# Self attention's query, key and value projections as three products of two-byte halves

## The chip, the cores and the metric

The kernel runs on one core of a Trainium2 chip. The metric is device time in microseconds (us), the median of several executions. Of the kernel before there are three: 1341.65, 1341.66 and 1341.92 us.

## The reference

The input `x` has 8 batches of 64 tokens of 512 numbers. Three layers are added to it one after the other: a cross attention to 1601 context rows, a self attention with relative distances, and a low-rank causal attention followed by a mixture of experts. The change is in the self attention, which is fed with the normalised rows (16 heads of 32 numbers; S is 64, M is 512):

```python
q = heads(hidden_states @ Wq + bq)
k = heads(hidden_states @ Wk + bk)
v = heads(hidden_states @ Wv + bv)
scores = jnp.einsum('bhqd,bhkd->bhqk', q, k)
pos_emb = dist_emb[pos_l - pos_r + M - 1]
rel_q = jnp.einsum('bhld,lrd->bhlr', q, pos_emb)
rel_k = jnp.einsum('bhrd,lrd->bhlr', k, pos_emb)
scores = (scores + rel_q + rel_k) / jnp.sqrt(D)
probs = jax.nn.softmax(scores, axis=-1)
```

The context of each head is then `probs @ v`, projected, added to the input and normalised. Each of the three projections multiplies 512 tokens by 512 numbers with a matrix of 512 by 512.

## The kernel before, in words

The program is a row of blocks, and at the end of each block all engines meet: query projection, cross attention (to about 800 us of the span), `project_stage` (the queries, keys, values and distance terms of the self attention, to about 883 us), `self_attention`, `low_rank_stage`, `causal_attention` and `experts`. Every engine has its own written order of instructions and waits on semaphores; no planner changes it.

`project_stage` (L887) runs like this.

- SyncE (SP) issues the loads of the three weight matrices, 1 MB each, in the order w2q, w2k, w2v, and then two loads of the distance embedding `emb` (L945 to L947). GpSimd (POOL) issues the load of the bias rows (L958).
- VectorE (DVE) finishes the normalisation and writes the rows `h` (L1059). TensorE (PE) turns them, 16 transposes (L867) in four groups, and DVE copies each group out of PSUM as `hT` in float32 (L1063).
- PE makes the query product and then the key product, each 16 matmuls of 128x128 by 128x512 in float32 (`pe_product`, L874; the trace has two records for each such matmul, so 32).
- Each of the four chunks of queries is split in two halves of float16: ScalarE (ACT) writes the high half (L1035) and DVE the low one, the rest (L1068). Both also write a padded copy by head, `qz` (ACT L1039, DVE L1073, four each). The keys go the same way (L1045, L1079), with two padded copies each, `kp`, which lie in the buffer `kz` (L1049, L1084). The distance embedding is split on ACT (L1031) and DVE (L1065) before that.
- PE then makes the distance terms, 24 jobs, each a sum over the three products low x high, high x low, high x high (L988 for the 16 of queries, L1000 for the 8 of keys). Jobs 0 to 3 wait for the low half of a chunk of keys, since they reuse its PSUM bank; from job 8 on, a job waits until the bank of the job eight before it is copied out.
- ACT copies out the even jobs, DVE the odd ones (`staged`, L1022 and L1025). Those of the 16 query jobs go to eight slots of `staging`, from where SP stores each one to DRAM in their order (L950); a slot is used again once its store has landed. When all have landed, SP loads them back turned by one place a row (L940): 4 loads in two groups. Key jobs are copied straight to `k_rel`.
- PE makes the value product last (L874 again), waiting for the copies of the last jobs. DVE adds two rows of constants (L1091, L1092), adds the bias to each quarter of the values (L1095), and writes the padded values `vz` (L1097, L1100).

In `self_attention` POOL adds the distance terms of batches 0 to 3 and DVE those of batches 4 to 7 (L1274); DVE waits for the second group of loads before it starts. Only then come DVE's additions to the scores (L1405), its maxima (L1408), the subtraction on POOL (L1358), the exponential on ACT (L1366), PE's transposes (L1297) and outputs (L1309), and the projection.

Of the kernel before, what the change touches and what calls it, by code (L numbers as in the profile page):

```python
# [11 lines left out]
F16 = mybir.dt.float16  # L12
# [3 lines left out]
ALU = mybir.AluOpType  # L16
# [3 lines left out]
P = 128  # L20
B, S, D = 8, 64, 512
T = B * S
# [864 lines left out]
def project_stage(nc, io, keep):  # L887


    with ExitStack() as ctx:  # L890
# [5 lines left out]

        hT, w2v, staging = sb("hT", [P, NK, T]), sb("w2v", [P, NK, D]), sb("staging", [P, 8, D])

# [17 lines left out]
        rows_in = sem("rows_in")  # L916
        weights_in = [sem(f"weights_in{n}") for n in range(3)]
        dve_done, h_ready = map(sem, ("dve_done", "h_ready"))
        hT_ps, hT_ready, k_ps, q_ps, v_ps, hi_ready = map(
# [8 lines left out]
        with nc.Block() as block:  # L928
# [32 lines left out]
            def _(pe):  # L961
                pe.wait_ge(h_ready, NT)
                for k in range(NK):
                    pe_transposes(nc, h, ps[:, k, :], k, ident).then_inc(hT_ps, 1)
                pe.wait_ge(weights_in[0], 16)
                pe.wait_ge(hT_ready, NK)
                for c in range(NK):
                    pe_product(nc, ps[:, 4 + c, :], lambda k: w2q[:, k, c * P:(c + 1) * P],
                               lambda k: hT[:, k, :], NK).then_inc(q_ps, 1)
                pe.wait_ge(weights_in[1], 16)  # L970
                for c in range(NK):
                    pe_product(nc, ps[:, c, :], lambda k: w2k[:, k, c * P:(c + 1) * P],
                               lambda k: hT[:, k, :], NK).then_inc(k_ps, 1)

# [30 lines left out]
                for n in range(JOBS):  # L1005
                    job(n)
                    (query_distances(n) if n < Q_JOBS else key_distances(n)).then_inc(rel_ps, 1)
                pe.wait_ge(weights_in[2], 16)
                for t in range(NT):

                    pe.wait_ge(act_staged if t % 2 == 0 else dve_staged, (JOBS - 8 + t) // 2 + 1)
                    pe_product(nc, ps[:, t, :], lambda k: hT[:, k, t * P:(t + 1) * P],
                               lambda k: w2v[:, k, :], NK).then_inc(v_ps, 1)

# [12 lines left out]
            @block.scalar  # L1027
            def _(act):
                norm.scalar(nc, act)
                act.wait_ge(emb_in, 32)  # L1030
                nc.scalar.copy(emb_s[:, 0], emb[:]).then_inc(emb_hi, 1)  # L1031

                for c in range(NK):
                    act.wait_ge(q_ps, c + 1)
                    nc.scalar.activation(qT_s[:, 0, c, :], ps[:, 4 + c, :], ACT.Identity,  # L1035
                                         bias=bias[:, B2Q + c:B2Q + c + 1]).then_inc(hi_ready, 1)
                    act.wait_ge(hi_ready, c + 1)
                    for j in range(4):
                        last = nc.scalar.activation(  # L1039
                            qz[:, 0, :, 2 * c + j // 2, :, j % 2], qT_s[:, 0, c, :].rearrange("p (b s) -> p b s", s=S), ACT.Copy,  # L1040
                            scale=const[:, C_HEAD32 + j:C_HEAD32 + j + 1])
                last.then_inc(z_hi, 1)
                for c in range(NK):
                    act.wait_ge(k_ps, c + 1)
                    nc.scalar.activation(kT_s[:, 0, c, :], ps[:, c, :], ACT.Identity,  # L1045
                                         bias=bias[:, B2K + c:B2K + c + 1]).then_inc(hi_ready, 1)
                    act.wait_ge(hi_ready, NK + c + 1)
                    for j in range(2):
                        nc.scalar.activation(  # L1049
                            kp[:, 0, :, :, 2 * c + j].rearrange("p s b -> p b s"), kT_s[:, 0, c, :].rearrange("p (b s) -> p b s", s=S), ACT.Copy,  # L1050
                            scale=const[:, C_PARITY + j:C_PARITY + j + 1])
                staged(act, nc.scalar.copy, 0, act_staged)

            @block.vector
            def _(dve):
                chain = Chain(dve, dve_done)
                norm.vector(nc, dve, chain, x1, 1e-5, stats=False)
                for t in range(NT):
# [6 lines left out]
                nc.vector.tensor_tensor(emb_s[:, 1], emb[:], emb_s[:, 0], ALU.subtract).then_inc(emb_lo, 1)  # L1065
                for c in range(NK):
                    dve.wait_ge(hi_ready, c + 1)
                    nc.vector.scalar_tensor_tensor(  # L1068
                        out=qT_s[:, 1, c, :], in0=ps[:, 4 + c, :], scalar=bias[:, B2Q + c:B2Q + c + 1],
                        in1=qT_s[:, 0, c, :], op0=ALU.add, op1=ALU.subtract).then_inc(lo_done, 1)  # L1070
                    dve.wait_ge(lo_done, c + 1)
                    for j in range(4):
                        last = nc.vector.tensor_scalar_mul(  # L1073
                            qz[:, 1, :, 2 * c + j // 2, :, j % 2], qT_s[:, 1, c, :].rearrange("p (b s) -> p b s", s=S),
                            const[:, C_HEAD32 + j:C_HEAD32 + j + 1])
                last.then_inc(z_lo, 1)
                for c in range(NK):
                    dve.wait_ge(hi_ready, NK + c + 1)
                    nc.vector.scalar_tensor_tensor(  # L1079
                        out=kT_s[:, 1, c, :], in0=ps[:, c, :], scalar=bias[:, B2K + c:B2K + c + 1],  # L1080
                        in1=kT_s[:, 0, c, :], op0=ALU.add, op1=ALU.subtract).then_inc(lo_done, 1)
# [162 lines left out]
def self_attention(nc, io, keep):  # L1244
# [3 lines left out]
    with ExitStack() as ctx:  # L1248
# [27 lines left out]
        with nc.Block() as block:  # L1276
# [929 lines left out]
```

## Time and profile before

| | us |
|---|---|
| median of three executions | 1341.66 |
| the profiled execution | 1338.14 |
| its span, first to last instruction | 1336.4 |
| PE busy | 1171.6 (88%) |
| DVE busy | 930.1 (70%) |
| ACT busy | 848.9 (64%) |

The share of busy time is a mean over stages that have different limits; the stage that the change touches is 83 us of the span. "Granted clock" is the share of TensorE's full 2.4 GHz that the chip lets through; it has two levels, 1.00 and 0.50 (1.2 GHz). All times of day below count from the start of the span.

### The profile page before, as it was taken

The numbers are of one execution on the slowest core, as the hardware profiler recorded it, in microseconds if no ns is written. First come the engines' busy times: TensorE is split into PE (matmuls) and PEld (weight loads), VectorE is DVE, ScalarE is ACT, GpSimd is POOL, SyncE is SP. The second block draws the span as 40 slices with busy tenths as digits, with TensorE's granted clock in tenths as the row PEclk, the third lists the DMA queues.
The fourth block names the chain that finished last, engine by engine and source line by source line (L and its number), as shares of the span: only waits on it lengthen the run. The fifth ranks groups of instructions, "written<-read, shape, count | busy, mean of one in ns | idle before, by whom it ended". The sixth has DMA issues, their size and how long they took to land. (4 is left out here: it accounts for less than half of the span.)

```text
span 1336.4 us, 25047 instructions
## 1 busy us (share of the span) xinstructions
PE 1171.6 (88%) x10506; PEld 739.4 (55%) x10506; DVE 930.1 (70%) x1475; ACT 848.9 (64%) x1011; POOL 74.0 (6%) x41
## 2 busy tenths in 40 slices
PE   5899999999999999999998768777556799999995
PEld 2455555554554555545554434644354788888883
DVE  5447767777777677677775645566577889999982
ACT  3447777677677776777775725712054678888872
POOL 0000000000000000000000000030021012111210
PEclk9999999999999999999999879888777899999998
DMA  6525675676565655764667433440153799999972
GB/s 212 158 64 120 113 146 116 102 168 118 100 147 110 143 112 110 163 122 99 155 110 155 83 52 140 118 104 0 40 201 109 245 340 373 372 365 364 362 269 48
DMA packets 304080, 214.71 MB, mean 161 GB/s; under 512 B 237520, under 2 KB 263760, under 8 KB 303568
## 3 DMA queue, kind: packets, MB, share of 16 engines
q1 hardware_dynamic: 301664, 207.87, 58.5%
q0 software_dynamic: 2304, 5.24, 2.0%
q8 instruction: 83, 1.36, 0.4%
q14 instruction: 29, 0.24, 0.1%
HBM read 146.76 MB, written 12.58 MB: 119 GB/s over the span
## 5 line engine op out<-in xcount | busy, mean ns | idle before, releaser
L716 PE MATMUL x_ring<-wv_s,ctx_s 128*128 128x512 f16 (+1 forms) x1248 | 282.7, 383 | 22.0 <-DVE qT L597 18.4
L716 PE MATMUL x_ring<-ctx_s,wk_s 128*128 128x402 f16 x1536 | 271.8, 334 | 3.7 <-DVE ctx_s L124 2.7
L1685 DVE SCALAR_TENSOR_TENSOR e_w<-e_raw,e_w 128x2048 f16<-128x2048 f32 x90 | 204.0, 2284 | 28.2 <-ACT e_w L1681 28.2
L716 PEld LDWEIGHTS x_ring<-wv_s,ctx_s 128*128 128x128 f16 (+1 forms) x1248 | 121.3, 100 | 172.5 <-DVE qT L597 21.2
L716 PEld LDWEIGHTS x_ring<-ctx_s,wk_s 128*128 128x128 f16 x1536 | 146.8, 98 | 125.9 <-issue 14.4
L1681 ACT ACTIVATE e_w<-e_raw 128x2048 f16<-128x2048 f32 x90 | 169.5, 1902 | 0.0
L1893 PE MATMUL e_ps<-e_outT,e_w 128*128 128x128 f16 x2880 | 163.6, 219 | 2.6 <-DVE e_w L1685 1.4
L1893 PEld LDWEIGHTS e_ps<-e_outT,e_w 128*128 128x128 f16 x2880 | 161.5, 98 | 3.2 <-DVE e_w L1685 1.6
L597 DVE SCALAR_TENSOR_TENSOR x_v<-x_ring,x_v 128x512 f16<-128x512 f32 (+1 forms) x104 | 70.5, 689 | 88.5 <-ACT x_v L512 87.8
L530 ACT ACTIVATE x_prob<-x_prob,x_negmax 128x1601 f32<-128x1601 f32 x64 | 104.0, 1625 | 37.3 <-DVE x_negmax L634 37.3
L512 ACT ACTIVATE x_v<-x_ring 128x512 f16<-128x512 f32 (+1 forms) x104 | 61.8, 594 | 103.3 <-PE x_ring L716 103.3
L597 DVE SCALAR_TENSOR_TENSOR x_prob_s<-x_prob,x_prob_s 128x1601 f16<-128x1601 f32 x64 | 116.7, 1824 | 12.1 <-ACT x_prob_s L538 12.1
L630 DVE CUSTOM_DVE_ANT_0 x_prob<-x_prob,x_mask 128x1601 f32<-128x1601 f32 x64 | 117.0, 1828 | 0.3 <-issue 0.3
L522 ACT ACTIVATE x_prob<-x_ps_s,x_shift 128x1608 f32<-128x1608 f32 x64 | 102.4, 1601 | 19.4 <-PE x_ps_s L743 18.4
L538 ACT ACTIVATE x_prob_s<-x_prob 128x1601 f16<-128x1601 f32 x64 | 98.1, 1533 | 0.2
L124 DVE TENSOR_TENSOR ctx_s<-ctx_raw,ctx_s 128x1608 f16<-128x1608 f32 x32 | 58.6, 1833 | 45.4 <-ACT ctx_s L116 45.4
L1893 PE MATMUL e_ps<-e_w,e_gT 128*128 128x512 f16 x360 | 83.2, 389 | 7.1 <-issue 3.8
L743 PE MATMUL x_ps_s<-x_kT_late,x_q_s 64*128 64x402 f16 x384 | 78.3, 337 | 0.0
L783 PEld LDWEIGHTS x_ps_o<-x_v,x_probT 128*128 128x128 f16 (+1 forms) x832 | 51.3, 98 | 21.3 <-DVE x L660 9.4
L783 PE MATMUL x_ps_o<-x_v,x_probT 128*128 128x128 f16 (+1 forms) x832 | 57.1, 219 | 5.8 <-DVE x L660 5.8
L1893 PEld LDWEIGHTS e_ps<-e_w,e_gT 128*128 128x128 f16 x360 | 34.9, 100 | 49.4 <-issue 8.2
L597 DVE SCALAR_TENSOR_TENSOR x_kT_late<-x_ring,bias_k,x_kT_late 128x402 f16<-128x402 f32 x64 | 39.8, 633 | 31.2 <-ACT x_kT_late L508 30.7
(254 smaller groups left out, 1409.2 us busy)
## 6 DMA issues: line engine op xcount, KB each, us to landing
e_raw<-in_w SPq DMA_DIRECT2D x90, 1024.0 KB, 7.4
ctx_raw<-in_ctxT SPq DMA_DIRECT2D x32, 804.0 KB, 5.9
x_mask_raw<-in_mask SPq DMA_DIRECT2D x16, 400.2 KB, 6.1
scratch_q_rel<-p_staging SPq DMA_DIRECT2D x16, 256.0 KB, 4.2
scratch_qT<-qT SPq DMA_DIRECT2D x4, 512.0 KB, 8.0
x_probT<-x_prob_s SPq DMA_TRANSPOSE x128, 3.9
q_rel<-scratch_q_rel SPq DMA_DIRECT2D x4, 512.0 KB, 7.0
x_q_raw<-scratch_qT SPq DMA_DIRECT2D x7, 256.0 KB, 4.2
```

The lines of the kernel that those rows point to most:

```text
L512: nc.scalar.activation(v[0:n, half, 0, kt, :], bank[0:n, :], ACT.Copy, scale=V_SCALE / W_SCALE).then_inc(job_hi, 1)
L522: nc.scalar.activation(prob[:, k, :].rearrange("p (c n) -> p c n", n=KC), ps_s[:, :, 0:KC], ACT.Identity, bias=shift[:]).then_inc(scores_r ...
L530: nc.scalar.activation(prob[:, k, 0:KEYS], prob[:, k, 0:KEYS], ACT.Exp, bias=negmax[:, k:k + 1], scale=SCALE / W_SCALE, accum_out=total[:, ...
L538: nc.scalar.activation(prob_s[:, k, 0, 0:KEYS], prob[:, k, 0:KEYS], ACT.Copy, scale=P_SCALE).then_inc(p_hi, 1)
L597: return nc.vector.scalar_tensor_tensor(out=out, in0=psum, scalar=scale, in1=hi, op0=op, op1=ALU.subtract)
L630: nc.vector.tensor_tensor_reduce(out=prob[:, k, 0:KEYS], in0=prob[:, k, 0:KEYS], in1=mask01[:], scale=1.0, scalar=LOWEST, op0=ALU.mult, op ...
L716: last = nc.tensor.matmul(out, a(i), b(j), start=(start and n == 0), stop=(stop and n == 2))
L743: last = nc.tensor.matmul(ps_s[:, j, 0:KC], q_s[row:row + S, i, 2 * p:2 * p + 2, :].rearrange("p h s -> p (h s)"), keys_at(c, k, j)[row:ro ...
L783: nc.tensor.matmul(ps_o[:, k * 128:(k + 1) * 128], probT[0:m, k, 0, kt, :], v[0:m, a.half(p), :, kt, cols], start=(kt == 0), stop=False)
L1681: self.nc.scalar.activation(self.part(n, 0), self.raw[:, n % RAW], ACT.Copy, scale=W_SCALE).then_inc(self.w_hi, 1)
L1685: self.nc.vector.scalar_tensor_tensor(out=self.part(n, 1), in0=self.raw[:, n % RAW], scalar=W_SCALE, in1=self.part(n, 0), op0=ALU.mult, op ...
L1893: last = nc.tensor.matmul(to, a(i), b(j), start=(start and n == 0), stop=(stop and n == 2))
```

## The change

The three projections are made of float16 halves, as the distance terms already are.

- The weights are multiplied by 32 (`W_SCALE`) and split: ACT writes the high half (`weights_high`), DVE the low one (`weights_low`). The halves of w2q and w2k lie in the first half of `kz`, those of w2v in `vz`; both are free at that time.
- ACT copies the turned rows out of PSUM as a high half, and DVE then writes the low half. In the order of both engines the first weight's split comes ahead of it.
- Each product is `three`: 48 matmuls in float16 in place of 16 in float32.
- Queries, keys and the distance embedding carry the factor 32 each (`bias_s` is the bias by 32), which the exponential takes out with its scale. The values have it taken out as the bias is added.
- `weights_high(2)` and `weights_low(2)` stand behind the last padded copies of the keys and ahead of `staged`.

```diff
-        hT, w2v, staging = sb("hT", [P, NK, T]), sb("w2v", [P, NK, D]), sb("staging", [P, 8, D])
+        hT_s, w2v, staging = sb("hT_s", [P, 2, NK, T], F16), sb("w2v", [P, NK, D]), sb("staging", [P, 8, D])
...
-                pe.wait_ge(weights_in[0], 16)
+                def three(out, lhsT, rhs):
+                    for k in range(NK):
+                        for n, (i, j) in enumerate(((1, 0), (0, 1), (0, 0))):
+                            last = nc.tensor.matmul(out, lhsT(i, k), rhs(j, k), start=(k == 0 and n == 0),
+                                                    stop=(k == NK - 1 and n == 2))
+                    return last
+
+                pe.wait_ge(w_lo, 1)
                 pe.wait_ge(hT_ready, NK)
                 for c in range(NK):
-                    pe_product(nc, ps[:, 4 + c, :], lambda k: w2q[:, k, c * P:(c + 1) * P],
-                               lambda k: hT[:, k, :], NK).then_inc(q_ps, 1)
-                pe.wait_ge(weights_in[1], 16)
+                    three(ps[:, 4 + c, :], lambda i, k: w_s[0][:, i, k, c * P:(c + 1) * P],
+                          lambda j, k: hT_s[:, j, k, :]).then_inc(q_ps, 1)
+                pe.wait_ge(w_lo, 2)
...
-                pe.wait_ge(weights_in[2], 16)
+                pe.wait_ge(w_lo, 3)
                 for t in range(NT):
...
             @block.scalar
             def _(act):
+                def weights_high(n):
+                    act.wait_ge(weights_in[n], 16)
+                    nc.scalar.activation(w_s[n][:, 0], (w2q, w2k, w2v)[n][:], ACT.Copy, scale=W_SCALE).then_inc(w_hi, 1)
+
                 norm.scalar(nc, act)
+                weights_high(0)
+                for k in range(NK):
+                    act.wait_ge(hT_ps, k + 1)
+                    nc.scalar.copy(hT_s[:, 0, k, :], ps[:, k, :]).then_inc(hT_hi, 1)
+                weights_high(1)
                 act.wait_ge(emb_in, 32)
-                nc.scalar.copy(emb_s[:, 0], emb[:]).then_inc(emb_hi, 1)
+                nc.scalar.activation(emb_s[:, 0], emb[:], ACT.Copy, scale=W_SCALE).then_inc(emb_hi, 1)
+                act.wait_ge(bias_ready, 1)
...
+                weights_high(2)
                 staged(act, nc.scalar.copy, 0, act_staged)
...
             @block.vector
+                def weights_low(n):
+                    dve.wait_ge(w_hi, n + 1)
+                    nc.vector.scalar_tensor_tensor(out=w_s[n][:, 1], in0=(w2q, w2k, w2v)[n][:], scalar=W_SCALE, in1=w_s[n][:, 0],
+                                                   op0=ALU.mult, op1=ALU.subtract).then_inc(w_lo, 1)
+
+                nc.vector.tensor_scalar_mul(bias_s[:], bias[:, B2Q:B2Q + 2 * NK], W_SCALE).then_inc(bias_ready, 1)
+                weights_low(0)
                 for k in range(NK):
-                    dve.wait_ge(hT_ps, k + 1)
-                    nc.vector.tensor_copy(hT[:, k, :], ps[:, k, :]).then_inc(hT_ready, 1)
+                    dve.wait_ge(hT_hi, k + 1)
+                    nc.vector.tensor_tensor(hT_s[:, 1, k, :], ps[:, k, :], hT_s[:, 0, k, :], ALU.subtract).then_inc(hT_ready, 1)
+                weights_low(1)
...
+                weights_low(2)
                 staged(dve, nc.vector.tensor_copy, 1, dve_staged)
...
-                    chain.link(nc.vector.tensor_tensor(v[:, t, :], ps[:, t, :], rows[:, R_B2V, :], ALU.add))
+                    chain.link(nc.vector.scalar_tensor_tensor(out=v[:, t, :], in0=ps[:, t, :], scalar=1.0 / W_SCALE,
+                                                              in1=rows[:, R_B2V, :], op0=ALU.mult, op1=ALU.add))
...
-                                         scale=SCALE).then_inc(exp_ready, 1)
+                                         scale=SCALE / (W_SCALE * W_SCALE)).then_inc(exp_ready, 1)
```

## Rows read from the trace of the kernel before

**Rows 1.** Busy time by engine in one stretch: us, engines, granted clock, DMA share, GB/s
```profile
1010.00:1336.00 326.00, 293.59 (x3858) 241.43 (x3856) 272.52 (x294) 231.79 (x193) 49.55 (x16) 0.94 0.83 291
```
**Rows 2.** Chain of waits, one piece of the experts: start, us, what
```profile
1123.20 5.34 PE e_ps L1893 x24
```
**Rows 3.** Timeline of ACT, 795 to 870: start, us, instruction, [idle before, releaser]
```profile
817.09 0.51 ACT L1031 CAST emb_s<-p_emb 128x384 f16<-128x384 f32 x1 [14.43 <-DMA p_emb<-in_emb_fwd]
817.50 0.68 ACT L1035 ACTIVATE q_rel<-p_ps,bias 128x512 f16<-128x512 f32 x1
...
852.82 2.38 ACT L1022 COPY p_staging<-p_ps 128x512 f32<-128x512 f32 x4
```
**Rows 4.** Busy time by engine, queries and keys
```profile
817.50:852.80 35.30, 26.14 (x116) 14.53 (x115) 24.50 (x35) 35.04 (x33) 0.00 (x0) 0.86 0.00 0
```
**Rows 5.** Timeline of PE, 800 to 880
```profile
804.87 3.67 PE L867 MATMUL p_ps<-const,h 128*128 128x128 f32 x16 [5.53 <-DVE h L1059]
809.42 13.97 PE L874 MATMUL p_ps<-p_hT,q_rel 128*128 128x512 f32 x32 [0.88 <-DVE p_hT L1063]
...
865.70 13.98 PE L874 MATMUL p_ps<-p_w2v,p_hT 128*128 128x512 f32 x32
```
**Rows 6.** Timeline of SP's DMA issues, 800 to 880
```profile
801.14 0.38 SPq L945 DMA_DIRECT2D q_rel<-in_w2q  x1
...
853.77 14.29 SPq L950 DMA_DIRECT2D scratch_q_rel<-p_staging  x16
871.05 7.00 SPq L940 DMA_DIRECT2D q_rel<-scratch_q_rel  x4
```
**Rows 7.** DMA issues, 795 to 890: size each, median us from issue to landing
```profile
q_rel<-in_w2q SPq DMA_DIRECT2D x1, 1024.0 KB, 5.3
k_rel<-in_w2k SPq DMA_DIRECT2D x1, 1024.0 KB, 11.2
```
**Rows 8.** Timelines of DVE and ACT, first 25 us
```profile
19.69 2.29 DVE L192 SCALAR_TENSOR_TENSOR wv_s<-q_wv,wv_s 128x2048 f16<-128x2048 f32 x1
...
15.88 1.91 ACT L205 ACTIVATE wv_s<-q_wv 128x2048 f16<-128x2048 f32 x1 [0.60 <-DMA q_wv<-in_wvT]
```
**Rows 9.** Timeline of DVE, 800 to 884
```profile
808.58 0.69 DVE L1063 COPY p_hT<-p_ps 128x512 f32<-128x512 f32 x1 [0.16 <-PE p_ps L867]
...
851.35 1.50 DVE L1022 COPY p_staging<-p_ps 128x512 f32<-128x512 f32 x2
...
869.44 2.28 DVE L1092 TENSOR_TENSOR x<-x,rows 128x2048 f32<-128x2048 f32 x1
...
879.78 0.69 DVE L1095 TENSOR_TENSOR x<-p_ps,rows 128x512 f32<-128x512 f32 x1 [2.74 <-PE p_ps L874]
...
883.01 0.22 DVE L1100 COPY vz<-const 128x64 f32<-128x64 f32 x1
```
**Rows 10.** Busy time by engine, with the granted clock third from the end
```profile
893.81:907.46 13.65, 9.96 (x91) 8.91 (x92) 9.75 (x27) 5.71 (x10) 5.73 (x6) 0.50 0.01 2
839.20:842.61 3.41, 0.28 (x5) 0.10 (x2) 1.92 (x2) 3.41 (x3) 0.00 (x0) 1.00 0.00 0
849.44:852.85 3.41, 3.41 (x34) 3.41 (x33) 3.41 (x4) 3.41 (x3) 0.00 (x0) 0.50 0.02 5
```
**Rows 11.** Busy time, stores and loads: DMA share and GB/s stand last
```profile
854.75:869.25 14.50, 14.39 (x293) 12.27 (x290) 7.54 (x10) 4.85 (x9) 0.00 (x0) 1.00 1.04 283
872.50:882.25 9.75, 7.17 (x17) 2.85 (x15) 3.81 (x6) 0.00 (x0) 0.00 (x0) 1.00 1.22 215
```
**Rows 12.** Timeline of all engines, 883 to 892
```profile
883.52 5.72 DVE L1274 TENSOR_TENSOR q_rel<-q_rel,k_rel 128x512 f32<-128x512 f32 x4 [0.30 <-PEq L928]
883.61 6.78 POOL L1274 TENSOR_TENSOR q_rel<-q_rel,k_rel 128x512 f32<-128x512 f32 x4 [80.68 <-POOLq L928]
889.17 0.68 DVE L1405 TENSOR_TENSOR kz<-s_ps,q_rel 128x512 f32<-128x512 f32 x1
...
890.64 1.04 POOL L1358 TENSOR_TENSOR kz<-kz,s_biggest 128x512 f32<-128x512 f32 x1 [0.26 <-DVE s_biggest L1408]
```
**Rows 13.** Timeline of DVE, 883 to 884
```profile
883.52 0.69 DVE L1274 TENSOR_TENSOR q_rel<-q_rel,k_rel 128x512 f32<-128x512 f32 x1 [0.30 <-PEq L928]
```

More of the change, by code:

```diff
@@ L895, in sem @@
             return ctx.enter_context(nc.semaphore("p_" + name))
-        hT, w2v, staging = sb("hT", [P, NK, T]), sb("w2v", [P, NK, D]), sb("staging", [P, 8, D])
+        hT_s, w2v, staging = sb("hT_s", [P, 2, NK, T], F16), sb("w2v", [P, NK, D]), sb("staging", [P, 8, D])
+        w_s = [keep["kz"][:, 2 * n:2 * n + 2].bitcast(F16).rearrange("p b h s -> p (b h s)").rearrange(
+            "p (i k n) -> p i k n", i=2, n=D) for n in range(2)]
+        w_s.append(keep["vz"][:].rearrange("p i t h d -> p (i t h d)")[:, 0:NK * D].bitcast(F16).rearrange(
+            "p (i k n) -> p i k n", i=2, n=D))
+        bias_s = sb("bias_s", [P, 2 * NK])
         w2k = keep["k_rel"][:, B * NP // 2:, :].rearrange("p i s -> p (i s)").rearrange("p (k n) -> p k n", n=D)
@@ L964, in _ @@
                     pe_transposes(nc, h, ps[:, k, :], k, ident).then_inc(hT_ps, 1)
-                pe.wait_ge(weights_in[0], 16)
+                def three(out, lhsT, rhs):
[5 more added lines that the diff above has]
+                pe.wait_ge(w_lo, 1)
                 pe.wait_ge(hT_ready, NK)
                 for c in range(NK):
-                    pe_product(nc, ps[:, 4 + c, :], lambda k: w2q[:, k, c * P:(c + 1) * P],
-                               lambda k: hT[:, k, :], NK).then_inc(q_ps, 1)
-                pe.wait_ge(weights_in[1], 16)
+                    three(ps[:, 4 + c, :], lambda i, k: w_s[0][:, i, k, c * P:(c + 1) * P],
+                          lambda j, k: hT_s[:, j, k, :]).then_inc(q_ps, 1)
+                pe.wait_ge(w_lo, 2)
                 for c in range(NK):
-                    pe_product(nc, ps[:, c, :], lambda k: w2k[:, k, c * P:(c + 1) * P],
-                               lambda k: hT[:, k, :], NK).then_inc(k_ps, 1)
+                    three(ps[:, c, :], lambda i, k: w_s[1][:, i, k, c * P:(c + 1) * P],
+                          lambda j, k: hT_s[:, j, k, :]).then_inc(k_ps, 1)
                 pe.wait_ge(emb_lo, 1)
@@ L1035, in _ @@
                     nc.scalar.activation(qT_s[:, 0, c, :], ps[:, 4 + c, :], ACT.Identity,
-                                         bias=bias[:, B2Q + c:B2Q + c + 1]).then_inc(hi_ready, 1)
+                                         bias=bias_s[:, c:c + 1]).then_inc(hi_ready, 1)
                     act.wait_ge(hi_ready, c + 1)
@@ L1045, in _ @@
                     nc.scalar.activation(kT_s[:, 0, c, :], ps[:, c, :], ACT.Identity,
-                                         bias=bias[:, B2K + c:B2K + c + 1]).then_inc(hi_ready, 1)
+                                         bias=bias_s[:, NK + c:NK + c + 1]).then_inc(hi_ready, 1)
                     act.wait_ge(hi_ready, NK + c + 1)
@@ L1068, in _ @@
                     nc.vector.scalar_tensor_tensor(
-                        out=qT_s[:, 1, c, :], in0=ps[:, 4 + c, :], scalar=bias[:, B2Q + c:B2Q + c + 1],
+                        out=qT_s[:, 1, c, :], in0=ps[:, 4 + c, :], scalar=bias_s[:, c:c + 1],
                         in1=qT_s[:, 0, c, :], op0=ALU.add, op1=ALU.subtract).then_inc(lo_done, 1)
@@ L1079, in _ @@
                     nc.vector.scalar_tensor_tensor(
-                        out=kT_s[:, 1, c, :], in0=ps[:, c, :], scalar=bias[:, B2K + c:B2K + c + 1],
+                        out=kT_s[:, 1, c, :], in0=ps[:, c, :], scalar=bias_s[:, NK + c:NK + c + 1],
                         in1=kT_s[:, 0, c, :], op0=ALU.add, op1=ALU.subtract).then_inc(lo_done, 1)
```

9 lines of the change are left out of this document (6 added, 3 removed).

## The prediction

> **What bounds the kernel now.** I read the page first, then busy time by stage, then the timeline of each engine through the stage of the change, and last the DMA issues. The long stage at the end, the experts, is filled by PE: 293.6 of 326 us [rows 1]. It starts when the attention before it is done, so I take a shift of the self attention to reach the end one for one. The rest of the kernel is not touched.
>
> In the stage itself PE is not what bounds. From 817.50 to 852.80 ACT is busy 35.04 of 35.30 us, writing the halves and padded copies of queries and keys; PE has 26.14 [rows 4]. ACT starts the queries at 817.50 because it had to wait for the distance embedding, landed at 817.09 [rows 3]; the query product, from 809.42 on, has its first chunk ready a quarter of 13.97 us later, about 812.9 [rows 5], and it lies waiting. The next bound is DMA: the stores of the query distances begin with ACT's first copy at 852.82 [rows 3], are issued from 853.77 [rows 6] and run without a gap at 283 GB/s from 854.75 to 869.25 [rows 11]. The turned loads follow at 871.05 [rows 6] and move data until 882.25 [rows 11]. Beside them runs the value product (865.70, 13.98 us [rows 5]), DVE's last value quarter at 879.78 and the padded values until 883.01 + 0.22 = 883.23 [rows 9]. That branch ends last: DVE starts the sums of distances at 883.52 and the first scores at 889.17 [rows 12]. The loads are only 1.3 us ahead of it (882.25 against 883.52). So two branches have to be followed: values, and stores with loads.
>
> **What gets cheaper.** 24 float16 matmuls of 512 columns take 5.34 us [rows 2], so 48 take 10.7. The float32 product takes 13.97 [rows 5]. The gain is 3.3 us a product. For queries and keys it lies behind ACT and is worth nothing. For the values it is on the value branch, worth 3.3 us there.
>
> **The start of the queries.** w2q is issued at 801.14 [rows 6] and lands 5.3 us later [rows 7], 806.45. ACT's high half: 1.91 us for the same shape [rows 8], to 808.4. DVE's low half: 2.29 [rows 8], to 810.75. ACT's copies of the turned rows (four in 2.38 us [rows 3]) lie beside it and end at 810.8. DVE's low halves of the rows follow: four at 0.69 [rows 9] less some overlap, 2.6 us, to 813.4. So PE starts 4.0 us later than 809.42. PE's transposes end at 804.87 + 3.67 = 808.54 [rows 5], so it then stands still 4.9 us. The trace shows what that does: through 839.20 to 842.61 PE was all but idle, and it was granted half the clock when it came back; its work from 849.44 to 852.85 still ran at 0.50, the lower level of 1.2 GHz [rows 10]. I expect half clock for the first 12 matmuls, 2 x 12 x 5.34/24 = 5.3 us, of which I take 5.2; so the first chunk of queries is done at 818.6. ACT is free for it at about 817.65, after the embedding. ACT's chain starts at 818.6 in place of 817.50: **+1.1 us**. With full clock from the first matmul on, PE would be ready earlier than ACT, and the shift +0.15. Afterwards a chunk costs PE 2.7 us and ACT 4.4 on average (35.3 us for eight), so ACT bounds as before. Key halves of w2k (landing 11.2 us after an issue just behind the first [rows 7], so 812.8) are done by 817.1 and delay nothing. The embedding's scale, `bias_s` and the exponential's scale cost no instruction in the chain but one of some 0.2 us on DVE, hidden while it waits for ACT.
>
> **The third weight.** It stands ahead of `staged` on both engines. ACT: 852.82 + 1.1 + 1.91 = 855.85 for its end. DVE waited for nothing here before and began to stage at 851.35 [rows 9]; now it waits for ACT, then takes 2.29, and begins at 858.15. This is the costly edit: behind it in DVE's queue are all odd copies, behind these SP's stores, which go in order, and PE's jobs from 9 on. The first store can go at about 856.5, the second only when DVE's first copy (0.69) is out, at 858.9. A store moves data 0.95 us after its issue (853.77 to 854.75). The 16 stores keep the 16 DMA engines busy for 14.7 us, 0.92 each, so the other 15 run from 859.85 to 873.65, where all 16 ended at 869.4: **+4.2 us**. The loads are then issued at 875.3 and move data until 886.5.
>
> **The value branch.** The last distance job waits for a copy that waits for a store, so the value product starts 4.2 later, 869.9, and ends at 880.6. DVE by then has added its rows (869.44 + 2.28 + 4.2 = 875.9), copied three quarters, and adds the last bias until 881.4 (0.75 for the fused form as against 0.69). The padded values took 883.23 - 880.47 = 2.75 us: 884.15. The block ends 0.3 later, 884.45. Nearly one microsecond later than before, and yet not last: the loads are, at 886.5. So the gain of the value product is swallowed whole, first by the shift, then because the branch has slack.
>
> **The sums.** DVE starts at 886.6 rather than 883.52, +3.1. Before, it had POOL at its side the whole time: 5.65 us to the first scores at 889.17, its first sum 0.69 us [rows 13], the others about 1.7, as POOL's are (6.78 for four) [rows 12]. Now POOL starts 2.1 us ahead and can do two sums at the 1.04 us of its other additions [rows 12]; only two are left to meet DVE's. DVE then has two slow and two fast: 2 x 1.72 + 2 x 0.65 = 4.75. First scores at 886.6 + 4.75 = 891.35, **+2.2 us**. The bounds: +1.2 if the clock comes back early in the queries, +3.1 if POOL does not gain from its head start.
> The rule of the Trainium skill that bears on it (GPSIMD Engine Reference, 1. Specifications) is that GpSimd's way into SBUF is shared with VectorE, with contention when VectorE has two SBUF inputs. The trace agrees: DVE's score addition, which has one input in PSUM, takes 0.68 us at 889.17 while POOL still sums [rows 12]. By that rule the meeting costs both only while both sum, and the +2.2 stands.
>
> **From there on.** The chain of scores, maxima, exponentials and outputs is moved as a whole. PE ran at half clock for 13.65 us of it, with 9.96 us of work [rows 10]; where the clock rises and falls against the moved work can give or take 1 to 2 us, and again ahead of the experts. I put this at zero.
>
> **The sum.** The profiled execution took 1338.14 us with a span of 1336.4: with 2.2 it is 1340.3. The median of the runs is 3.5 above the profiled one, so 1343.9 us.
>
> **The rivals.**
> *A, the clock takes more (slower).* After the shift, PE's transposes, outputs and first float32 projections of the self attention fall more into half clock. For it: PE has gaps there all along, and full clock returned only at 907.46 [rows 10]. One quarter of a float32 product takes 3.5 us (13.97 by four [rows 5]) and would take as much again. +2.2 + 3.5 gives 1347.4. It decides if full clock returns after the first projection has begun. Chance 0.25.
> *B, the other side: the clock gives.* Half of the 9.96 us in 893.81 to 907.46 is what full clock would save if all of it were on the path: 5.0. PE's scores now run longer beside DVE (later start of the chain, same PE), so it may still be fully clocked when the transposes begin. 2.2 - 5.0 = -2.8 gives 1338.9, and with the early clock at the queries too 1337.9. Against it: DVE, POOL and ACT lie between PE's pieces, so not all is on the path. It decides from about 4.9 us of gain. Chance 0.10.
> The Trainium skill (TensorE: Matmul & The Clock Gate, What's actually happening) has the clock's return depend on where the work falls against a count that runs freely and doesn't start with the kernel. That would leave both A and B open from run to run; the three runs before, within 0.3 us of each other, don't show such a scatter.
> *C, the loads are late without cost.* If the stores are less shifted than I think (DVE's low half hidden, or the second store no bottleneck as the first slots drain faster), the value branch binds: at no shift it ends 3.3 us early, but the loads' 882.25 still holds DVE at 882.4, 1.1 below before. 1340.5, no change that can be told. Chance 0.10.
> The forecast, stores and loads as the bound, has 0.55.
>
> **How the numbers follow.** What a measurement can tell here is about 0.2%, 2.7 us. The forecast's own range is 1342.5 to 1345.5, nearly all within 0.2% (1344.3 is the limit), its upper bound of +3.1 and some of the clock beyond it. Faster by more than 0.2%: B, 0.10. Within: C 0.10 and three quarters of the forecast, 0.41, together 0.51. Slower: A 0.25 and the rest of the forecast, 0.14, together 0.39. For eight in ten the range goes from 1339.8, leaving out most of B, to 1347.4, leaving out the far end of A.
>
> **What would show it.** Right: matmuls of the queries begin near 813.4 at half clock; ACT's first query near 818.6; DVE's first staged copy near 858; second store near 859; turned loads near 875; the value product some 10.7 us; DVE's sums released by DMA and not by the block's end, near 886.6; POOL's first two sums near 1.04 us. Wrong: sums of DVE before 884, or a value branch that ends last. If the first scores come at 891.3 and the time is still off by more than 2 us, it is the clock behind them.

## The result: 1344.5 us, 2.9 above before, by the way that was worked out

The kernel after has a median of 1344.54 us over 19 runs (1340.36 to 1347.99), the kernel before 1341.66 over the 19 beside them (1337.46 to 1345.75). The ratio is 1.0022, with a 95% interval of 1.0011 to 1.0032: slower by 1.5 to 4.3 us. The forecast was 1343.9. With more runs the kernel before shows a scatter of 8 us that its first three did not; so the single times are read below only with their intervals, and the mechanism is read from the stage itself. I call **the stage** the stretch from PE's first transpose of `h` (L867, 804.87 before) to DVE's first addition to the scores (889.17 before [rows 12]): 84.30 us before.

The timeline of the kernel after (start, us, instruction, idle before it and what ended it), PE and ACT:

```profile
806.12 3.68 PE L867 MATMUL p_ps<-const,h 128*128 128x128 f32 x16 [5.53 <-DVE h L1084]
814.74 23.59 PE L975 MATMUL p_ps<-p_hT_s,kz 128*128 128x512 f16 x96 [4.95 <-DVE p_hT_s L1095]
...
871.14 10.52 PE L975 MATMUL p_ps<-vz,p_hT_s 128*128 128x512 f16 x48
...
820.12 0.69 ACT L1059 ACTIVATE q_rel<-p_ps,p_bias_s 128x512 f16<-128x512 f32 x1 [2.47 <-PE p_ps L975]
...
855.50 2.20 ACT L1045 ACTIVATE vz<-p_w2v 128x2048 f16<-128x2048 f32 x1
```

The same for DVE, POOL and SP's issues:

```profile
857.73 2.29 DVE L1088 SCALAR_TENSOR_TENSOR vz<-p_w2v,vz 128x2048 f16<-128x2048 f32 x1 [3.30 <-ACT vz L1045]
859.94 2.48 DVE L1036 COPY p_staging<-p_ps 128x512 f32<-128x512 f32 x4
...
885.00 0.22 DVE L1137 COPY vz<-const 128x64 f32<-128x64 f32 x1
888.48 4.29 DVE L1311 TENSOR_TENSOR q_rel<-q_rel,k_rel 128x512 f32<-128x512 f32 x4 [3.26 <-DMA q_rel<-scratch_q_rel]
892.69 0.68 DVE L1442 TENSOR_TENSOR kz<-s_ps,q_rel 128x512 f32<-128x512 f32 x1
...
885.60 5.41 POOL L1311 TENSOR_TENSOR q_rel<-q_rel,k_rel 128x512 f32<-128x512 f32 x4 [81.43 <-POOLq L935]
...
858.19 15.35 SPq L957 DMA_DIRECT2D scratch_q_rel<-p_staging  x16
876.63 6.64 SPq L947 DMA_DIRECT2D q_rel<-scratch_q_rel  x4
```

The reader is to see three things. ACT, which before was itself late for the queries, now waits 2.47 us for PE. DVE waits 3.30 for ACT's part of the third weight, and begins its copies of the distances only at 859.94. And DVE's sums, which before were released by the end of the block, are now released by a DMA, 3.26 us after the padded values are done. The value product takes 10.52 us for 13.98 before [rows 5] (10.7 were worked out), and has no part in the delay.

Counted from the first transpose, with the forecast's times less 804.87:

| us behind the first transpose | before | forecast | after | after, 2nd profile |
|---|---|---|---|---|
| PE's first query matmul | 4.55 | 8.5 | 8.62 | 8.63 |
| ACT's first query | 12.63 | 13.7 | 14.00 | 13.90 |
| DVE's first staged copy | 46.48 | 53.3 | 53.82 | 53.72 |
| turned loads issued | 66.18 | 70.4 | 70.51 | 70.63 |
| padded values done | 78.36 | 79.3 | 79.10 | 80.46 |
| DVE's sums begin | 78.65 | 81.7 | 82.36 | 82.81 |
| first scores | 84.30 | 86.5 | 86.57 | 87.78 |

### The profile page after: what moved, and what is told of

Read it like the earlier page. It is cut to its first block and busy times, and to the rows that moved or that the text cites. A ratio compares the mean times of both kernels' runs of the same rounds, so it can differ in the third digit from the quotient of the medians.

```text
span 1343.2 us, 25156 instructions
## 1 busy us (share of the span) xinstructions
PE 1167.0 (87%) x10554; PEld 734.7 (55%) x10554; DVE 935.0 (70%) x1479; ACT 856.8 (64%) x1018; POOL 72.5 (5%) x41
## 3 DMA queue, kind: packets, MB, share of 16 engines
q8 instruction: 83, 1.36, 0.4%
## 5 line engine op out<-in xcount | busy, mean ns | idle before, releaser
L530 ACT ACTIVATE x_prob<-x_prob,x_negmax 128x1601 f32<-128x1601 f32 x64 | 104.0, 1625 | 36.6 <-DVE x_negmax L634 36.6
```

Of the source, the lines that this page charges most:

```text
L530: nc.scalar.activation(prob[:, k, 0:KEYS], prob[:, k, 0:KEYS], ACT.Exp, bias=negmax[:, k:k + 1], scale=SCALE / W_SCALE, accum_out=total[:, ...
```

## The experiments

All stage times are counted as in the table, from one profile of each kernel unless a second is named. Where a kernel was timed several times, the ratio is to the kernel before on the same chip. v_late, v_four and the repeats of both kernels were executed once each, for the profile; their times (1340.61, 1349.34, 1345.93 for before and 1341.65 for after) decide nothing, and the two repeats even stand in the other order than the medians.

**Early: the place of the third split.**

```diff
                 nc.scalar.activation(emb_s[:, 0], emb[:], ACT.Copy, scale=W_SCALE).then_inc(emb_hi, 1)
+                weights_high(2)
...
-                weights_high(2)
                 staged(act, nc.scalar.copy, 0, act_staged)
```

(The same on DVE, behind the embedding's low half.)

> Of the kernel after, the split of the third weight is moved on ACT and DVE from ahead of the copies of the distances to behind the distance embedding's split, where ACT stood 2.5 us before the first query. The stage is read from the first transpose of h to DVE's first addition of scores: 84.3 us before, 86.6 after. Theory (the place of the third split costs the stores 3 us, the clock at the queries 1.4): the stores begin about 3 us earlier than after, and the stage is 83.1 us, the time about 1.2 below before. Rival (the front costs it all, the third split is hidden): 86 us or more, since ACT now does the same work earlier. Rival (the loads do not bind): the gain shows in the stores but not at the first scores.

Measured: stage 83.10 us, loads issued at 67.03, DVE's sums at 79.45. The time is 1.0002 of before (0.9991 to 1.0014), so the times don't tell whether it is 1.2 us below before; against the kernel after (1.0022) it is 2.7 us of the 3.5 that the stage gave, and with both intervals anything from 0.6 to 4.8. Timeline of ACT and DVE in this kernel:

```profile
821.21 0.52 ACT L1054 ACTIVATE emb_s<-p_emb 128x384 f16<-128x384 f32 x1 [1.24 <-DMA p_emb<-in_emb_fwd]
821.64 1.89 ACT L1045 ACTIVATE vz<-p_w2v 128x2048 f16<-128x2048 f32 x1
823.92 0.69 ACT L1060 ACTIVATE q_rel<-p_ps,p_bias_s 128x512 f16<-128x512 f32 x1 [0.39 <-PE p_ps L975]
...
889.56 3.72 DVE L1311 TENSOR_TENSOR q_rel<-q_rel,k_rel 128x512 f32<-128x512 f32 x4 [3.80 <-DMA q_rel<-scratch_q_rel]
```

The 1.89 us fit into what was ACT's wait for the first query, of which 0.39 is left. The theory holds: the place of one instruction on each of two engines cost 3.5 us. The loads still bind (3.80 us of waiting). DVE's sums begin 0.8 us later than before (79.45 for 78.65), and the stage is still 1.2 below before, since POOL now starts its sums 3.4 us ahead of DVE and DVE's take 3.65 us for 5.65.

**v_late and v_early: the values alone.** Both are the kernel before with only the value product in halves; in v_late the third split stands where the kernel after has it, and w2v is loaded third as before (second in v_early). The edit of v_early:

```diff
-                    pe_product(nc, ps[:, t, :], lambda k: hT[:, k, t * P:(t + 1) * P],
-                               lambda k: w2v[:, k, :], NK).then_inc(v_ps, 1)
+                    for k in range(NK):
+                        for n, (i, j) in enumerate(((1, 0), (0, 1), (0, 0))):
+                            last = nc.tensor.matmul(ps[:, t, :], hT_s[:, i, k, t * P:(t + 1) * P], w_s[:, j, k, :],
+                                                    start=(k == 0 and n == 0), stop=(k == NK - 1 and n == 2))
+                    last.then_inc(v_ps, 1)
...
+                nc.scalar.copy(hT_s[:, 0], hT[:]).then_inc(hT_hi, 1)
+                act.wait_ge(weights_in[2], 16)
+                nc.scalar.activation(w_s[:, 0], w2v[:], ACT.Copy, scale=W_SCALE).then_inc(w_hi, 1)
                 act.wait_ge(emb_in, 32)
```

> The kernel before with the value product alone in halves: queries, keys and distances stay as they were, without the factor; w2v is loaded second, its split and that of the rows stand ahead of the embedding's on ACT and DVE. Theory (the loads end 1.3 us ahead of the value branch before, and POOL's head start shortens DVE's sums to 4.2 us): stage 82 us, 2.3 below before, time about 1339.5. Rival (the value branch binds throughout): 3.3 to 3.4 us less, stage 80.9. Rival (the splits at the front delay the first query): no gain, or above 84.3.

> The kernel before with the value product alone in halves, the third weight split where the kernel after has it, ahead of the copies of the distances; the rows are split earlier, where both engines stand. Against v_early it shows the price of the place. Theory: DVE's first staged copy about 6 us later than before (52.4 us behind the first transpose of h, 46.5 before), loads issued at 69.1 (66.2 before), sums released by DMA at 81.0, first scores at 85.2 us: 0.9 above before and 2.9 above v_early. Rival (the queries' clock alone makes the kernel after slow): 82.3 as v_early.

Measured: v_early has a stage of 82.32 us, and 82.34 when profiled again; v_late 85.63 (85.2 expected), with DVE's first staged copy at 52.54 (46.45 in v_early), loads issued at 69.52 (66.13 in v_early) and the sums at 81.31. The place alone is worth 3.3 us, with the same product. Timeline of DVE in v_late:

```profile
855.08 2.29 DVE L1102 SCALAR_TENSOR_TENSOR vz<-p_w2v,vz 128x2048 f16<-128x2048 f32 x1 [3.32 <-ACT vz L1063]
857.28 2.48 DVE L1030 COPY p_staging<-p_ps 128x512 f32<-128x512 f32 x4
```

Timeline of v_early around the end of the block:

```profile
884.92 0.22 DVE L1118 COPY vz<-const 128x64 f32<-128x64 f32 x1
...
885.52 5.40 POOL L1292 TENSOR_TENSOR q_rel<-q_rel,k_rel 128x512 f32<-128x512 f32 x4 [77.19 <-POOLq L932]
888.80 3.87 DVE L1292 TENSOR_TENSOR q_rel<-q_rel,k_rel 128x512 f32<-128x512 f32 x4 [3.66 <-DMA q_rel<-scratch_q_rel]
892.59 0.68 DVE L1423 TENSOR_TENSOR kz<-s_ps,q_rel 128x512 f32<-128x512 f32 x1
```

The value branch ends 3.5 us earlier, the loads don't move, and DVE waits 3.66 for them: of the 3.5 us only 0.1 reaches the start of the sums (78.53 for 78.65), and another 1.9 come from POOL's head start. The theory had the right stage, but its premise that the loads end 1.3 us ahead of the value branch was wrong. In the kernel before, the last of the four loads (issue, then microseconds from issue to landing) is this:

```profile
875.74 2.31 SPq L940 DMA_DIRECT2D q_rel<-scratch_q_rel  x1
q_rel<-scratch_q_rel SPq DMA_DIRECT2D x1, 512.0 KB, 7.3
```

It lands at 883.04, 0.8 us after the last data moved (882.25 [rows 11]) and 0.5 ahead of DVE's start at 883.52. In v_early the last load landed 7.6 us after its issue at 881.16, at 888.76, and DVE began at 888.80. The time of v_early was 1.0004 (0.9990 to 1.0018). It was run again for that:

> v_early once more, for its time: its stage was 2.0 us below before, its 12 runs gave 1.0004 (0.9990 to 1.0018), which leaves out a gain of 2.0 us (0.9985) only just. Theory (the gain at the first scores reaches the end): the runs of both jobs together near 0.9985. Rival (it is given back behind the first scores): 1.000 again.

0.9992 (0.9980 to 1.0005). The mean of the two is 0.9998, about 0.9989 to 1.0007 by the two intervals, which leaves out the 0.9985 that 2.0 us would be, if narrowly. In neither profile is the gain given back behind the first scores (177.3 and 177.4 us from there to the experts, 178.3 before). Why the times show less than the stage is open.

**qk_only: queries and keys alone**, the values in float32, no third split.

```diff
+                for k in range(NK):
+                    act.wait_ge(hT_ready, k + 1)
+                    nc.scalar.copy(hT[:, k, :], ps[:, k, :]).then_inc(hT_full, 1)
                 weights_high(1)
...
-                weights_high(2)
```

> The kernel after with the value product in float32 as before: no third split, the turned rows are copied by ACT in float32 too. Theory (for queries and keys the faster product gives nothing and the front costs 1.4 us by the clock): stage 84.3 + 1.4 = 85.7 us, the sums of distances released by the block's end, 1343. Rival (what the products of queries and keys save in PE's time reaches the path): stage below 84.3.

Measured: stage 85.05 us, time 1.0027 (1.0011 to 1.0043). ACT's first query came at 13.79 as in the kernel after, 1.2 us late; DVE's sums are released by the block's end and take their full length:

```profile
887.12 5.72 DVE L1314 TENSOR_TENSOR q_rel<-q_rel,k_rel 128x512 f32<-128x512 f32 x4 [0.30 <-PEq L937]
892.76 0.68 DVE L1445 TENSOR_TENSOR kz<-s_ps,q_rel 128x512 f32<-128x512 f32 x1
```

The products of queries and keys save PE some 4 us (96 matmuls in 23.59 in the kernel after, half clock included, for 13.97 + 13.90) and give nothing. The stage is 0.75 longer, less than the 1.4 expected: ACT was 1.2 late, but the value product began only 0.74 later (61.57 for 60.83). The time is 3.6 us above before, 1.5 at the least, where the stage gives 0.75; this is open as in v_early.

**Warm: PE kept busy ahead of the queries.**

```diff
+                for n in range(16):
+                    nc.tensor.matmul(ps[:, 7, 0:P], ident, ident, start=True, stop=True)
                 pe.wait_ge(w_lo, 1)
```

> The kernel after with 16 matmuls of the identity with itself (float32, 128 columns) behind the transposes, into a PSUM bank that is free, so that PE doesn't stand still before the queries; they add work that nothing uses. Theory (the half clock of the first 12 query matmuls makes ACT late): first query chunk 2.4 us earlier, ACT's first query right behind the embedding, stage 84.2 us in place of 86.6. Rival (ACT is late because PE starts late, not because it is slow): ACT's first query within 0.5 us of the kernel after, stage 86.6. Rival (the extra matmuls run at half clock and delay PE): ACT later, stage above 86.6.

Timelines of PE and ACT in this kernel:

```profile
813.58 3.74 PE L980 MATMUL p_ps<-const 128*128 128x128 f32 x32
818.72 20.88 PE L975 MATMUL p_ps<-p_hT_s,kz 128*128 128x512 f16 x96 [1.40 <-DVE p_hT_s L1097]
...
822.46 0.52 ACT L1056 ACTIVATE emb_s<-p_emb 128x384 f16<-128x384 f32 x1 [1.24 <-DMA p_emb<-in_emb_fwd]
822.89 0.67 ACT L1061 ACTIVATE q_rel<-p_ps,p_bias_s 128x512 f16<-128x512 f32 x1
```

PE starts at the same place (8.50) but needs 20.88 us for the 96 matmuls in place of 23.59, and ACT's first query follows the embedding without a wait, at 12.67 as in the kernel before. So the half clock was what made ACT late, as the first theory has it; the windows of the kernel after show it (busy time of PE, PEld, DVE, ACT, POOL, then clock, DMA share, GB/s):

```profile
814.74:820.20 5.46, 5.46 (x13) 1.87 (x14) 2.76 (x2) 1.71 (x3) 0.00 (x0) 0.50 0.33 118
820.26:838.00 17.74, 17.74 (x84) 8.07 (x83) 12.65 (x23) 17.58 (x23) 0.00 (x0) 1.00 0.00 0
```

The stage is 85.17, 1.4 below after and not 2.4: DVE staged 1.36 earlier, but from there to the loads it took 0.9 longer (17.57 us for 16.69), so the sums began only 0.5 earlier (81.89 for 82.36); the other 0.9 is POOL's head start (sums of 3.28 us for 4.21). That ACT was late by the clock is shown; how much of the stage it cost is not, since two profiles of the kernel after differ by 1.2 us (below). The time is 1.0009 (0.9995 to 1.0024), which cannot be told from the kernel after.

**Early and warm together.**

> The kernel after with both repairs: the third split behind the embedding's, and 16 idle matmuls ahead of the queries. Theory: the two are independent, early took 3.5 us off and warm 1.4, so 86.6 - 4.9 = 81.7 us for the stage, and ACT's first query at 12.7 us behind the first transpose. Rival (with the third split at the front ACT is busy when the query is ready, and warm adds nothing): 83.1 as early, since ACT's 1.9 us lie between the embedding and the first query.

The rival was right in its mechanism. The query should be ready as in warm, but ACT is in the third split:

```profile
820.46 0.52 ACT L1056 ACTIVATE emb_s<-p_emb 128x384 f16<-128x384 f32 x1 [1.23 <-DMA p_emb<-in_emb_fwd]
820.89 1.89 ACT L1047 ACTIVATE vz<-p_w2v 128x2048 f16<-128x2048 f32 x1
822.70 0.67 ACT L1062 ACTIVATE q_rel<-p_ps,p_bias_s 128x512 f16<-128x512 f32 x1
```

The first query is at 14.20, later than in early (13.81). The stage was 84.54, 1.4 above early, which the rival did not have either: the stores took 18.0 us from the first to the issue of the loads in place of 16.9. Busy time of the engines and granted clock (third from the end) from 48.4 us behind the first transpose on, early_warm and then early:

```profile
856.90:860.10 3.20, 3.20 (x33) 3.20 (x32) 1.83 (x4) 3.20 (x5) 0.00 (x0) 0.50 0.06 17
```
```profile
858.60:861.80 3.20, 3.20 (x61) 3.20 (x59) 2.01 (x4) 3.04 (x5) 0.00 (x0) 1.00 0.20 55
```

Full clock came back some 3 us later in early_warm, and PE made 33 distance matmuls there where early made 61. That this is the 1.4 us is argued and not shown. The time is 0.9988 (0.9973 to 1.0003), within the scatter of early's. What hides behind a wait is not hidden once the wait is gone: both repairs used the same 2.5 us of ACT's waiting.

**v_four: a fourth product, low x low, for the values.**

```diff
-                        for n, (i, j) in enumerate(((1, 0), (0, 1), (0, 0))):
+                        for n, (i, j) in enumerate(((1, 1), (1, 0), (0, 1), (0, 0))):
```

> The kernel after with a fourth product, low x low, in the value projection: 64 matmuls in place of 48, 3.5 us more of PE. Theory (the value branch had 3.3 us to spare, but POOL's head start hangs on it): block ends at 82.9 us behind the first transpose in place of 79.5, DVE's sums start then (82.4 after), have POOL beside them all the time and take 5.6 in place of 4.2: first scores 88.5, only 2.0 above after. Rival (the value branch is on the path): 90.1. Rival (nothing hangs on it): 87.1.

```profile
891.15 0.22 DVE L1140 COPY vz<-const 128x64 f32<-128x64 f32 x1
...
891.67 5.72 DVE L1314 TENSOR_TENSOR q_rel<-q_rel,k_rel 128x512 f32<-128x512 f32 x4 [0.30 <-PEq L935]
...
891.76 6.78 POOL L1314 TENSOR_TENSOR q_rel<-q_rel,k_rel 128x512 f32<-128x512 f32 x4 [86.16 <-POOLq L935]
897.32 0.68 DVE L1445 TENSOR_TENSOR kz<-s_ps,q_rel 128x512 f32<-128x512 f32 x1
```

The stage is 89.78, between the theory's 88.5 and the first rival's 90.1, and nearer to the rival's. But the value product started 1.3 us later than in the kernel after (66.31 for 65.02), with PE at half clock among the distance jobs (0.50 granted from 862 to 865). The fair partner is the second profile of the kernel after (below), which had the same fall and its value product at 66.39: against its 87.78 the fourth product costs 2.0 us, as the theory has it, and not the 3.5 of the rival. Against the first profile the padded values are 4.7 later and the first scores 3.2; the missing 1.5 is the 3.0 us by which the values were ahead of the sums there, less the head start lost, with DVE back at 5.65 us from the start of its sums to the scores. So the value branch had slack, as said, though not so much that its end is free of charge.

**Repeats of both kernels.**

> The kernel before, profiled once more. Theory (the executions of one kernel differ by where TensorE's clock falls, mostly ahead of the stage and behind it): the first transpose of h is anywhere from 804.9 to 810.3 us, as the six profiles so far have it, and the stage from it to the first scores is again 84.3 within 0.3. Rival (those 5 us belong to the kernels, by where their code or buffers lie): 804.9 again.

> The kernel after, profiled once more. Theory (the stage is a property of the kernel, what lies ahead and behind scatters with the clock): stage 86.6 within 0.4 again, with the first transpose anywhere from 804.7 to 810.3 and 177 to 182 us from the first scores to the experts' steady run. Rival (the 2.3 us of the stage were one of the clock's whims): 85.5 or less.

The kernel before, second profile:

```profile
809.08 1.33 PE L867 MATMUL p_ps<-const,h 128*128 128x128 f32 x5 [5.53 <-DVE h L1059]
...
893.43 0.68 DVE L1405 TENSOR_TENSOR kz<-s_ps,q_rel 128x512 f32<-128x512 f32 x1
...
1075.27 5.08 PE L1893 MATMUL e_ps<-e_w,e_gT 128*128 128x512 f16 x15 [2.28 <-DVE e_gT L2054]
```

The stage is 84.35, for 84.30 in the first. But the first transpose is 4.2 us later (804.87 before [rows 5]), and the first scores are 181.84 us ahead of the experts in place of 178.30. The same kernel spends 7.7 us more in code that is the same. The kernel after has its stage at 87.78 in the second profile (86.57 in the first), 1.2 longer where 0.4 at most was expected; the rival (85.5 or less) had it nearer to before, and it is further away. As in v_four, the clock fell among the distance jobs (0.70 granted between 860 and 865), the value product began 1.4 later, and POOL's head start shrank from 2.9 to 2.0 us. So the stage of the kernel after is 2.3 to 3.4 us above before, and as far as two profiles of each show, it depends on the clock more than that of before does.

**Balanced: a version that beats both.** The profiles say that ACT's chain of queries and keys is the bound [rows 4]. Two of its padded key copies go to DVE, which waits there for ACT; the values are as in v_early.

```diff
-                    for j in range(2):
+                    for j in range(1 if c % 2 == 0 else 2):
                         nc.scalar.activation(
                             kp[:, 0, :, :, 2 * c + j]...
...
+                    if c % 2 == 0:
+                        nc.vector.tensor_scalar_mul(
+                            kp[:, 0, :, :, 2 * c + 1]...
```

> v_early, and two of ACT's eight padded copies of the keys' high halves (one each of chunks 0 and 2) are made by DVE. Theory (ACT's 35 us of queries and keys bound the stage, and what they give moves stores and loads with them): ACT saves 2 x 2.4 us, DVE takes 1.3 each in its waits; first staged copy 4.3 to 4.8 us earlier, first scores at 78.0 us against 82.3 in v_early, time about 1335.6, 6 below before. Rival (the distance jobs of PE, at half clock, or DVE become the bound there): 80 us or more.

> The kernel before, all products in float32, with only the two padded copies of the keys moved from ACT to DVE as in balanced. Theory (ACT's chain is the bound, and the halves of the values are worth what lies between the value branch and the loads plus POOL's head start, some 1 to 2 us): first scores 4.3 us earlier than before, 80.0 us, the sums of distances released by the block's end and 5.6 us long; balanced had 78.7. Rival (balanced owes its gain to the faster value product): 82 or more.

Measured: balanced has its first staged copies at 43.3 (DVE) and 43.7 us (ACT), loads issued at 62.15, a stage of 78.65 and a time of 0.9942 of before (0.9923 to 0.9962): 1334.1 us in six runs, 5 to 10 us less than the kernel before. bal_f32, the same move with all products in float32, has a stage of 80.46, and its time is 0.9989 (0.9975 to 1.0003). Timeline of DVE in balanced and, behind it, in bal_f32:

```profile
881.59 4.51 DVE L1296 TENSOR_TENSOR q_rel<-q_rel,k_rel 128x512 f32<-128x512 f32 x4 [3.03 <-DMA q_rel<-scratch_q_rel]
886.02 0.68 DVE L1427 TENSOR_TENSOR kz<-s_ps,q_rel 128x512 f32<-128x512 f32 x1
```
```profile
880.35 5.72 DVE L1278 TENSOR_TENSOR q_rel<-q_rel,k_rel 128x512 f32<-128x512 f32 x4 [0.30 <-PEq L928]
885.99 0.68 DVE L1409 TENSOR_TENSOR kz<-s_ps,q_rel 128x512 f32<-128x512 f32 x1
```

In the stage the move gives 3.8 us and the faster value product another 1.8, the same 1.8 to 2.0 as in v_early. The measured time of balanced fell by more than its stage (7.8 for 5.7), that of bal_f32 by less (1.5 for 3.8); DVE's first staged copy was 3.1 us earlier and not 4.3 to 4.8 as expected, ACT's was 4.3 (43.65 for 47.93 in v_early). By the stage the order is balanced, bal_f32, before; of the times only balanced's is clear of the kernel before.

## Why the prediction was right, point by point

- **Where the bound lies.** Right. ACT's chain, then stores and loads; the 3.3 us that PE saves for queries and for keys are worth nothing (qk_only), and those of the values are swallowed by the loads (v_early: DVE waits 3.66 us for them). But the loads were closer than the text read them: it took the end of the moved data (882.25) for the end of the loads, which land at 883.04, so the 1.3 us of slack were 0.5. Rival C counted on it: without any shift DVE was to start 1.1 us earlier, and in v_early it started 0.1 earlier.
- **The start of the queries.** +4.0 us worked out, +4.07 measured (8.62 for 4.55). The half clock was foreseen for 12 matmuls and lasted 13. ACT's delay was put at 1.1 and is 1.37; w2q landed 0.3 us later than before (5.6 us behind its issue for 5.3 [rows 7]), which PE's start passes on in part. That it is the clock was shown by warm.
- **The third weight.** Worked out as DVE's start at 53.3 and found at 53.82. ACT's high half held up its queue 2.1 us and not 1.91. The price of this edit, +4.2 less 1.1 for the clock, was 3.1 and is 3.3 to 3.5 (v_late against v_early, early against after).
- **Stores and loads.** A shift of 4.2 us, measured 4.33. Here two small errors cancel: the second store was issued 54.5 us behind the first transpose (54.0 worked out), the loads 16.0 us behind it (16.4 worked out). A store moves data 0.98 us after its issue by the rows that the text names, not 0.95, which changes nothing.
- **The value branch.** Foreseen at 79.3, found at 79.10 and 80.46. The fused bias took 0.69, not 0.75. What the text didn't have is that this branch can begin 1.3 us late by the clock (v_four, the second profile of after), which costs nothing while the loads bind but takes from POOL's head start.
- **The sums.** Foreseen 4.75 us, found 4.21 and 4.97, with head starts of 2.9 and 2.0 us. POOL alone takes 1.25 us a sum, not the 1.04 of its other additions (two in 2.49 us, below); this error was outweighed by a longer head start, since DVE's wait was 0.6 longer than worked out. That wait is mostly the landing of the loads, 0.8 us behind their last data. So the start of the sums was 0.6 too early in the forecast and the sums 0.5 too long, and that the first scores met it to 0.1 us is in part luck; in the second profile they are 1.3 later than forecast.
- **From there on.** Put at zero. From the first scores to the experts it was 178.30 and 181.84 before, 179.95 and 177.95 after: two profiles of each show no difference that belongs to the change. But rival A's mechanism does occur. The first float32 projection of the self attention in the first profile of the kernel after, and in its second:

```profile
911.68 5.37 PE L874 MATMUL s_ps<-s_wo,s_outT 128*128 128x512 f32 x8 [2.32 <-issue]
```
```profile
911.86 3.67 PE L874 MATMUL s_ps<-s_wo,s_outT 128*128 128x512 f32 x8 [0.52 <-issue]
```

In the first, the granted clock was 0.68 over these 5.37 us. The same 5.37 stand in early, v_late, v_four and balanced, and these five profiles have 179.6 to 180.0 us from the first scores to the experts; of the other nine, in which it took 3.67, seven have 177.1 to 178.3. It costs 1.7 us, half of A's 3.5. Both profiles of before have 3.67, one of two of after has 5.37: whether the change makes it more frequent is open. The two above 181 (the second of before, and early_warm) have another cause, which was not followed.
- **The scatter.** Here the text was wrong. It took three runs within 0.3 us as evidence that the clock does not differ from run to run, and against what the Trainium skill says (TensorE: Matmul & The Clock Gate, What's actually happening), that the point of the clock's return depends on where the work falls. 19 runs span 8 us. The traces agree with the page: at the same time of the span of the kernel before, the granted clock was 1.00 in one profile and 0.50 in the other (239.65 to 243.07, below).

The text gave 0.51 to a change within 0.2% and 0.39 to a slower kernel; the measured 0.22% (0.11 to 0.32) lies just behind that limit, so the less likely of the two came true by a hair. That the median is 2.9 above before and the stage 2.3 to 3.4 is in agreement, but no proof of one for one: in the other kernels stage and time differ by up to 3 us.

## What to carry to other kernels

A product made cheaper on an engine that isn't the bound is paid for by the engines that prepare its operands, so cost the preparation at the place where it stands in their queues: two instructions of 2 us ahead of the first copy of a DMA-bound phase cost 3.5 us, and behind another wait nothing. Ask of each wait what already uses it, since two repairs that hide behind the same wait don't add. And measure a stage from one mark in the trace to another when whole times scatter by more than the effect; three runs that agree don't show that there is no scatter.

## What the runs showed of the hardware

**TensorE's clock falls at other places in each execution, and such a fall can be seen as a step in time.** Followed by ACT's exponentials in the cross attention (L530), the two profiles of the kernel before run 1.55 us apart at 213, 3.21 apart at 246, 4.16 at 347, 2.47 at 450 and 4.14 at 515: steps of 1.7 us or of 1.0. Kernel before, first profile, then the second:

```profile
213.13 1.62 ACT L530 ACTIVATE x_prob<-x_prob,x_negmax 128x1601 f32<-128x1601 f32 x1
...
246.58 1.62 ACT L530 ACTIVATE x_prob<-x_prob,x_negmax 128x1601 f32<-128x1601 f32 x1
...
239.65:243.07 3.42, 3.42 (x45) 2.22 (x43) 2.65 (x4) 2.34 (x4) 0.00 (x0) 1.00 0.67 125
```
```profile
214.68 1.62 ACT L530 ACTIVATE x_prob<-x_prob,x_negmax 128x1601 f32<-128x1601 f32 x1
...
249.79 1.62 ACT L530 ACTIVATE x_prob<-x_prob,x_negmax 128x1601 f32<-128x1601 f32 x1
...
239.65:243.07 3.42, 3.42 (x16) 1.75 (x15) 0.33 (x1) 1.69 (x2) 0.00 (x0) 0.50 0.42 80
```

In the second, PE ran at half clock from 239.65 to 243.07, where in the first it had the full one, and the gap grew by 1.66 us, half of that stretch. Only this step was traced to the clock; the others are of similar size. A further 1.5 us between the two is there already at the first exponential (52.83); it was not followed.

**GpSimd's head start shortens VectorE's sums, and by more per microsecond the longer it is.** DVE's four sums, from their start to the first scores, took 5.65 us with POOL at their side from the start (before, v_four, qk_only), 4.97 with POOL 2.0 us ahead, 4.43 with 2.6 (balanced), 4.21 with 2.9, 3.79 with 3.3 (v_early) and 3.28 with 3.9 (warm). The first 2.0 us gave 0.7 us, the next 2.0 gave 1.7. POOL's first two sums in the kernel after, without DVE:

```profile
885.60 2.49 POOL L1311 TENSOR_TENSOR q_rel<-q_rel,k_rel 128x512 f32<-128x512 f32 x2 [81.43 <-POOLq L935]
```

That is 1.25 us each; all four took 5.41, for 6.78 where DVE was there from the start.
